# Turning the input to channels on VectorE instead of TensorE, with its norm moved into the weights and the rotation tables

## The chip, the cores and the metric

The kernel runs on one core of a Trainium2 chip. Its time is the device time of one execution in microseconds (us); the median of three runs is shown, and one execution was taken by the profiler. TensorE (PE) multiplies matrices into PSUM, VectorE (DVE), ScalarE (ACT) and GpSimd (POOL) work elementwise, SyncE (SP) issues nearly all DMAs. Each engine runs its own list of instructions in order, and the lists meet at semaphores.

## The reference

32 sequences of 512 tokens and 256 channels pass one layer of two halves:

```
x = x + layernorm(mixer(layernorm(x)))
x = x + layernorm(ffn(layernorm(x)))

mixer(u): q = rope(u @ W_q.T)                  # 256 -> 256, heads of 16 channels, rotated by position
          h = rmsnorm(q) ; z, xBC, dt = split(h @ W_zxbcdt.T)
          xBC = silu(causal_conv4(xBC)) ; state space scan over xBC, dt (8 heads of 64, state 128)
          y = rmsnorm((scan + D * x) * silu(z)) ; return y @ W_out.T + q
ffn(v):   shared gated MLP (512 hidden) + 16 experts of 64 hidden, 4 chosen per token by router
```

layernorm(x) is (x − mean) / sqrt(var + 1e-5), without weights. What matters here is the very first step: layernorm of the input, the product with W_q, and the rotation.

## The kernel before, in words

All products that need full precision are split: a float32 operand becomes a rounded high part and the low rest, and three matmuls (high x high, high x low, low x high) take the place of one. ACT makes the high parts (a copy that rounds), VectorE or POOL the low parts (original minus high).

The kernel is a pipeline over the 32 sequences. In one pass three sequences are in work: part "p" prepares the next one (norm, q, rotation, h by channel), part "a" does the mixer of the present one, part "f" the FFN of the one before, and a rest "g" finishes the one before that. The stages are `lead` (p alone), `first` (p and a), `iteration` (once without g, then 29 times in a loop), `tail`, `drain` and `last`. In each stage every engine has an order written out by hand, such as `rest(10); rest(11)` on POOL; PSUM banks are handed out by a `Plan`, which names for each bank who waits for its filling and who frees it. Part p has one bank (`ppb`), the mixer three (`apb`), the FFN two (`fpb`), and two more gather the output (`acc`).

Part p, half by half (s = 0, 1, two blocks of 128 tokens each), goes this way before the change. SP's `load_next` loads x[i] by tokens into xsP, which lies in the memory of hTh; it waits for hT_read, which PE signals in `project_z(3, 1)`. VectorE's `moments_px` (L1069) takes mean and variance. POOL's `norm_px` (L596) makes from them, by `norm_terms` (L585), the factor prstd = (var + eps)^−0.5 and the shift pnb = −mean x prstd. ACT's `norm_x` (L793) writes the normalised x to xn. PE's `x_by_channel` (L1465) transposes it into ppb, 4 transposes of 128x128 a half. ACT's `evac_xT` (L808) rounds it to xTh, and VectorE's `x_low` (L1073) subtracts xTh from the PSUM bank into xTl. PE's `project_q` (L1469) multiplies 12 matmuls of 256 columns. VectorE's `rope` (L1077) multiplies q by sin_t into xn and by cos_t into qrot; POOL's `rope_sum` (L600) adds the two. `norm_q`, `h_by_channel`, `h_high` and `h_low` follow, and hTh, hTl are read by the mixer's `project_z` and `project_x`.

Names that the prediction uses besides: `diagonal(c)` (PE, L1568), `chunk_y(c)` (VectorE, L1186; its signal y_ready is L1195), `gated(c)` (POOL, L625: xD and zs), `mask(c)` (POOL, on the decay rows that SP's `decay_rows(c)` loads into seg), the product of decay and CB (VectorE, L1166), S<-S,el (VectorE, L1177, in `new_state`), `combine(j)` and `rest(j)` (POOL, L649 and L656) for the FFN's hidden block j; `rest(j)` makes the low part of the block, and its signal (L660) is what PE's `down(j)` (L1612) waits for. `down(10)` and `down(11)` of a sequence stand at the head of the next pass on PE:

```python
project_z(0, 0); project_z(1, 0); ffn_by_channel(0); project_x(4); ffn_by_channel(1)
if g: down(10)
```

Of the kernel before, what the change touches and what calls it, by code (L numbers as in the profile page):

```python
# [33 lines left out]
def build(nc, x, wq_t, wzx_t, conv_w, conv_b, dt_bias, a_log, d_param, npw, ngw, wo_t,  # L34
# [6 lines left out]
    with ctx:  # L41
# [23 lines left out]
        hTh, xsP = with_alias("hTh", [P, KD, T], "xsP", [P, NT, D])  # L65

# [42 lines left out]
        cT = sb("cT", [P, E * NT])  # L109
# [4 lines left out]
        pre = th  # L114
# [37 lines left out]
        class Plan:  # L152
# [7 lines left out]
            def filled_count(self, part, engine, upto=None):  # L160
# [71 lines left out]
                    "yT1", "out0", "yo3", "yd3", "yT2", "yT3", "out1"),  # L232
                ("p", "DVE"): (
                    "xT0", "xT1")}, (4, 5, 0, 1, 2, 3)),
# [51 lines left out]
        class Way:  # L286
# [22 lines left out]
            "hT_read": ("SP", "p", 1, True), "xp_loaded": ("DVE", "p", 16, False),  # L309
            "px_moments": ("POOL", "p", 1, False), "px_norm": ("ACT", "p", 1, False),  # L310
            "xn_ready": ("PE", "p", 2, False), "p_for_ACT": ("ACT", "p", filled_count("p", "ACT"), False),
# [64 lines left out]
        s_low = [ctx.enter_context(nc.semaphore(f"w_low{n}")) for n in range(3 * KD + 3 + 3)]  # L376
        s_early = ctx.enter_context(nc.semaphore("early_consts_loaded"))
# [41 lines left out]
        SPLIT = [([(WQW[:], wq_t.rearrange("(k p) n -> p k n", p=P))], [(WQW[:], WQH[:], WQL[:], None)])]  # L419
# [41 lines left out]
        def _(sp):  # L461
# [75 lines left out]
            def lead():  # L537
                settle_p()

            def first(i):  # L540
                decay_store(); decay_rows(0); load_next(i + 1); decay_rows(1); decay_rows(2); decay_rows(3)
                keep_q(); load_x(i)
# [20 lines left out]
            load_next(0)  # L563
            load_consts()
# [10 lines left out]
        def _(pool):  # L575
# [19 lines left out]

            def norm_px():  # L596
                pool.wait_ge(sem["px_moments"], 1)
                norm_terms(pmv, pve, prstd, pnb, slice(0, NT), "px_norm")
# [101 lines left out]
            def lead():  # L700
                norm_px(); rope_sum(0); root_q(0); rope_sum(1); root_q(1)
# [3 lines left out]
            def first():  # L705
                mask(0); decayed(0); mask(1); decayed(1); norm_px(); gated(0); mask(2); decayed(2); mask(3)
                gated(1); gated(2); root_y(0); rope_sum(0); root_q(0); norm_mixed(0); gated(3); rope_sum(1)
                root_q(1); root_y(1); norm_x1(0); norm_mixed(1); norm_x1(1)
# [3 lines left out]
            def iteration(i, g=True):  # L712
# [7 lines left out]
                rope_sum(0); rest(7); norm_mixed(0); combine(8); gated(3); rest(8); root_q(0); combine(9)  # L720
                root_y(1); rope_sum(1); rest(9); root_q(1); norm_mixed(1); norm_x1(0); combine(10); norm_x1(1)
                combine(11); rest(10); rest(11)
# [36 lines left out]
        def _(act):  # L759
# [23 lines left out]
            def split_high(n):  # L783
                loads, pieces = SPLIT[n]
                act.wait_ge(w_loaded[n], 16 * len(loads))
# [999 lines left out]
```

## Time and profile before

| | us |
|---|---|
| median of three runs | 3100.74 (3092.09 to 3104.34) |
| the profiled execution | 3100.98 |
| its span, first to last instruction | 3099.3 |
| PE busy | 3020.9 (97%) |
| VectorE busy | 2378.1 (77%) |
| POOL busy | 2047.3 (66%) |
| ACT busy | 1912.2 (62%) |
| hardware DMA queue | 20.8% of 16 engines |

The span is what the device time is made of. An engine's busy share is an average over the whole span; how the engines wait for each other within one pass of the loop stands in the timelines, and the granted TensorE clock of the whole execution is 0.988 of full speed.

### The profile page before, as it was taken

How to read it: one execution, taken by the hardware profiler on the slowest of the kernel's cores; microseconds unless marked ns; L12 is line 12 of the kernel's file. 1: busy time of each engine (PE TensorE's matmuls, PEld its weight loads, DVE VectorE, ACT ScalarE, POOL GpSimd, SP SyncE). 2: the span in 40 equal slices, each digit the busy share in tenths (PEclk: the TensorE clock that was granted, in tenths of full speed). 3: DMA queues.
4: the chain of work that ended last, by engine and by line, in shares of the span. 5: the costliest groups of instructions: out<-in, count | busy, mean ns of one | idle time of the engine just before them, and what ended most of it. 6: DMA issues, size and time to landing. Idle time of an engine off the chain costs nothing.

```text
span 3099.3 us, 65999 instructions
## 1 busy us (share of the span) xinstructions
PE 3020.9 (97%) x21504; PEld 2600.8 (84%) x21504; DVE 2378.1 (77%) x5136; ACT 1912.2 (62%) x4117; POOL 2047.3 (66%) x2311
## 2 busy tenths in 40 slices
PE   5799999999999999999999999999999999999997
PEld 4688888888888888888888888888888888888876
DVE  5877887777887778787778777778777778777762
ACT  5566665666666666666566666556666566656562
POOL 2477666677666677666677666677666776666774
PEclk7999999999999999999999999999999999999998
DMA  3123222223222223222222222222222222222221
GB/s 126 42 70 90 75 82 62 68 68 89 75 75 68 68 68 89 75 66 69 70 74 82 79 68 62 65 88 78 79 68 61 68 89 77 80 62 68 68 83 42
DMA packets 153547, 227.36 MB, mean 73 GB/s; under 512 B 30624, under 2 KB 98976, under 8 KB 153504
## 3 DMA queue, kind: packets, MB, share of 16 engines
q1 hardware_dynamic: 136608, 210.05, 20.8%
q0 software_dynamic: 16896, 16.78, 3.8%
q8 instruction: 22, 0.36, 0.1%
q14 instruction: 21, 0.17, 0.0%
HBM read 174.87 MB, written 35.13 MB: 68 GB/s over the span
## 4 chain that ended last, share of the span: by engine, by line
PE 86%; POOL 7%; DVE 1%; issue 1%; DMA 1%; ACT 0%; SPq 0%; POOLq 0%; DVEq 0%; ACTq 0%
PE fpb L1443 32%; PE apb L1443 19%; PE acc L1623 16%; PE apb L1576 4%; PE apb L1452 4%; PE apb L1559 2%; PE ppb L1443 2%; PE apb L1566 2%; POOL hid L653 1%; PE ppb L1462 1%; POOL hidL L658 1%; PE fpb L1492 1%; PE fpb L1494 1%; PE apb L1546 1%; POOL xD L628 1%
## 5 line engine op out<-in xcount | busy, mean ns | idle before, releaser
L658 POOL TENSOR_TENSOR hidL<-hid,hidH 128x512 fp32r<-128x512 f32 x384 | 559.2, 1456 | 204.1 <-ACT hidH L913 196.2
L913 ACT CAST hidH<-hid 128x512 fp32r<-128x512 f32 x384 | 236.6, 616 | 422.0 <-POOL hid L653 312.7
L1129 DVE SCALAR_TENSOR_TENSOR xc<-apb,cw,xc 128x511 f32<-128x511 f32 (+2 forms) x576 | 428.0, 747 | 73.3 <-ACT xc L833 45.4
L1623 PE MATMUL acc<-WDH,hidH 128*128 128x256 f32 x1536 | 457.5, 298 | 5.9 <-POOLq L660 4.8
L1623 PE MATMUL acc<-WDL,hidH 128*128 128x256 f32 x1536 | 430.2, 280 | 0.0
L1623 PE MATMUL acc<-WDH,hidL 128*128 128x256 f32 x1536 | 430.2, 280 | 0.0
L653 POOL TENSOR_TENSOR hid<-hid,cb 128x512 f32<-128x512 f32 x256 | 347.5, 1357 | 40.2 <-DMA cb<-c_row 15.8
L1248 DVE TENSOR_TENSOR hid<-hid,fpb 128x512 f32<-128x512 f32 x384 | 260.2, 678 | 127.4 <-PE fpb L1443 114.6
L1443 PE MATMUL fpb<-fTh,UH 128*128 128x512 f32 x768 | 336.8, 439 | 0.0
L1443 PE MATMUL fpb<-fTh,GH 128*128 128x512 f32 x768 | 317.5, 413 | 0.0
L851 ACT ACTIVATE seg<-seg,acs 128x128 f32<-128x128 f32 x1024 | 313.4, 389 | 4.1 <-POOL seg L613 3.8
L1623 PEld LDWEIGHTS acc<-WDH,hidH 128*128 128x128 f32 x1536 | 289.7, 189 | 28.4 <-POOLq L660 12.9
L1443 PE MATMUL fpb<-fTh,GL 128*128 128x512 f32 x768 | 304.6, 397 | 0.0
L1443 PE MATMUL fpb<-fTl,GH 128*128 128x512 f32 x768 | 304.1, 396 | 0.0
L1443 PE MATMUL fpb<-fTh,UL 128*128 128x512 f32 x768 | 302.8, 394 | 0.0
L1443 PE MATMUL fpb<-fTl,UH 128*128 128x512 f32 x768 | 302.8, 394 | 0.0
L1623 PEld LDWEIGHTS acc<-WDL,hidH 128*128 128x128 f32 x1536 | 290.0, 189 | 12.8 <-issue 7.2
L902 ACT ACTIVATE hid<-fpb 128x512 f32<-128x512 f32 x384 | 228.0, 594 | 111.6 <-PE fpb L1443 61.6
L1623 PEld LDWEIGHTS acc<-WDH,hidL 128*128 128x128 f32 x1536 | 289.8, 189 | 0.0
L628 POOL TENSOR_TENSOR xD<-xD,xdt 128x512 f32<-128x512 f32 x128 | 210.0, 1641 | 21.0 <-DVEq L1195 20.8
L833 ACT ACTIVATE xc<-apb,cbv,cw 128x512 f32<-128x512 f32 x192 | 148.9, 776 | 109.9 <-PE apb L1443 65.0
L1166 DVE TENSOR_TENSOR seg<-seg,CBs 128x1024 f32<-128x1024 f32 x128 | 177.9, 1390 | 11.7 <-ACT seg L851 2.3
(191 smaller groups left out, 8544.6 us busy)
## 6 DMA issues: line engine op xcount, KB each, us to landing
seg<-acs_row SPq DMA_DIRECT2D x128, 512.0 KB, 4.3
cb<-c_row SPq DMA_DIRECT2D x512, 128.0 KB, 2.9
xsP<-in_x SPq DMA_DIRECT2D x32, 512.0 KB, 3.7
xc<-qrot SPq DMA_DIRECT2D x32, 512.0 KB, 3.4
xc<-in_x SPq DMA_DIRECT2D x32, 512.0 KB, 4.4
out<-xc SPq DMA_DIRECT2D x32, 512.0 KB, 2.9
out<-xn POOLq DMA_DIRECT2D x32, 512.0 KB, 6.1
ZL_loaded<-in_wzx_t SPq DMA_DIRECT2D x2, 512.0 KB, 4.6
```

Source lines behind the costliest of these rows:

```text
L628: own.do(G.tensor_tensor(xD[:, c % 2, :], xD[:, c % 2, :], xdt[:, c % 2, :], ALU.add))
L653: G.tensor_tensor(hid[:, j % 2, :], hid[:, j % 2, :], cb[:, r % 2, :], ALU.mult).then_inc(sem["routed_ready"], 1)
L658: own.do(G.tensor_tensor(hidL[:, j % 2, :], hid[:, j % 2, :], hidH[:, j % 2, :].bitcast(fp32), ALU.subtract))
L833: A.activation(xc[:, b, :], way.bank(f"xc{b}")[:], ACT.Identity, bias=cbv[:, b:b + 1], scale=cw[:, b, TAPS - 1:TAPS]).then_inc(sem["conv_f ...
L851: ins = A.activation(seg[:, c % 2, h, :], seg[:, c % 2, h, :], ACT.Exp, bias=acs[:, 0, c * HS + h:c * HS + h + 1])
L902: own.do(A.activation(hid[:, j % 2, :], way.bank(f"G{j}")[:], ACT.Silu))
L913: A.copy(hidH[:, j % 2, :], hid[:, j % 2, :]).then_inc(sem["hidden_high"], 1)
L1129: ins = V.scalar_tensor_tensor(xc[:, b, s:], src[:, 0:T - s], cw[:, b, TAPS - 1 - s:TAPS - s], xc[:, b, s:], ALU.mult, ALU.add)
L1166: V.tensor_tensor(seg[:, c % 2, :, :], seg[:, c % 2, :, :], CBs[:, c, :].unsqueeze(1).broadcast_to([P, HS, P]), ALU.mult).then_inc(sem["m_ ...
L1248: own.do(V.tensor_tensor(hid[:, j % 2, :], hid[:, j % 2, :], way.bank(f"U{j}")[:], ALU.mult))
L1443: ins = nc.tensor.matmul(dst, l, r, start=n == 0, stop=n == total - 1)
L1623: ins = nc.tensor.matmul(dst, l[:, w, tk], r[:, j, :], start=j == 0 and t % 2 == 0 and n == 0, stop=j == HB - 1 and n == 2, skip_group_che ...
```

## The change

x is loaded a second time, in blocks: xB (in the memory of hTl) gets, in each of 4 quarters of the partitions, 32 tokens by 64 channels side by side, so that VectorE's transpose of 32x32 blocks (`turn_x`) leaves xT with channels on partitions. The blocks put the channels on partitions in another order than before, so the query weights are loaded in that order too. The norm no longer acts on x: the mean is taken out of the query weights (in the lead PE sums their columns, `sum_columns`, and VectorE subtracts 1/256 of the sum, `centre_q`), and the factor prstd is multiplied by POOL into per-token tables cos_r and sin_r, which `rope` uses. ACT's `norm_x`, PE's `x_by_channel` and `evac_xT` go; `x_high` and `x_low` work from xT in SBUF. xT lies in the memory of xTl, into which `x_low` writes in place. `load_blocks` waits for hT_low_read, which ACT signals in `silu_z(3, 1)`. Two smaller edits: cT shares the memory of th, and some semaphore settlings on PE stand elsewhere.

The diff, cut to its core (PE's, ACT's and POOL's orders lose the calls of the removed functions; POOL's is otherwise the same; `first` has turn_x(0) behind moments_px() and turn_x(1) behind rope(0) as well, and `lead` has both with centre_q() between them):

```diff
+        hTl, xB = with_alias("hTl", [P, KD, T], "xB", [P, T // Q, KD * Q])
+        xTh, (xTl, xT) = sb("xTh", [P, KD, T // 2], f32r), with_alias("xTl", [P, KD, T // 2], "xT")
...
+            "hT_read": ("SP", "p", 1, True), "hT_low_read": ("SP", "p", 1, True),
+            "xb_loaded": ("DVE", "p", 16 * (P // Q), False), "xt_ready": ("ACT", "p", 2, False),
+            "xp_loaded": ("DVE", "p", 16, False),
+            "px_moments": ("POOL", "p", 1, False), "px_norm": ("DVE", "p", 1, False),
+            "xl_ready": ("PE", "p", 2, False), "p_for_ACT": ("ACT", "p", filled_count("p", "ACT"), False),
             "p_for_DVE": ("DVE", "p", filled_count("p", "DVE"), False),
             "p_out_ACT": ("PE", "p", freed_count("p", "ACT"), False),
-            "p_out_DVE": ("PE", "p", freed_count("p", "DVE"), False), "xh_ready": ("DVE", "p", 2, False),
-            "xn_free": ("ACT", "p", 1, 3), "q_kept": ("DVE", "p", 16, True),
+            "xh_ready": ("DVE", "p", 2, False),
+            "xn_free": ("DVE", "p", 1, 3), "q_kept": ("DVE", "p", 16, True),
...
-        SPLIT = [([(WQW[:], wq_t.rearrange("(k p) n -> p k n", p=P))], [(WQW[:], WQH[:], WQL[:], None)])]
+        SPLIT = [([(WQW[:, k, :], wq_t.rearrange("(q k r) n -> k q r n", k=KD, r=Q)[k]) for k in range(KD)], [(WQW[:], WQH[:], WQL[:], None)])]
...
+            def load_blocks(i):
+
+                sp.wait_ge(sem["hT_low_read"], 1)
+                blocks = x[i].rearrange("(b j) (q n) -> q j b n", j=Q, q=P // Q)
+                for q in range(P // Q):
+                    sp.dma_start(xB[q * Q:(q + 1) * Q, :, :], blocks[q]).then_inc(sem["xb_loaded"], 16)
...
             def iteration(i, g=True):
                 save_x1(i - 1); decay_store(); decay_rows(0); decay_rows(1); combine_store(); combine_rows(0)
-                load_next(i + 1); combine_rows(1); decay_rows(2); decay_rows(3); combine_rows(2); keep_q()
-                combine_rows(3); load_x(i); combine_rows(4); combine_rows(5); combine_rows(6); combine_rows(7)
+                load_next(i + 1); combine_rows(1); load_blocks(i + 1); decay_rows(2); decay_rows(3); combine_rows(2)
+                keep_q(); combine_rows(3); load_x(i); combine_rows(4); combine_rows(5); combine_rows(6)
+                combine_rows(7)
...
             def norm_px():
                 pool.wait_ge(sem["px_moments"], 1)
-                norm_terms(pmv, pve, prstd, pnb, slice(0, NT), "px_norm")
+                own.do(G.tensor_scalar(pve[:], pmv[:, :, 1], 1.0, EPS, ALU.mult, ALU.add))
+                own.do(G.tensor_tensor(prstd[:], pve[:], mhalf[:], ALU.pow))
+                by_row = prstd[:].unsqueeze(2)
+                G.tensor_tensor(cos_r[:], cos_t[:], by_row.broadcast_to([P, NT, HALF]), ALU.mult)
+                G.tensor_tensor(sin_r[:].rearrange("p t a f -> p t (a f)"), sin_t[:].rearrange("p t a f -> p t (a f)"),
+                                by_row.broadcast_to([P, NT, 2 * HALF]), ALU.mult).then_inc(sem["px_norm"], 1)
...
-            def norm_x(s):
-                act.wait_ge(sem["px_norm"], 1)
-                if s == 0:
-                    act.wait_ge(sem["xn_free"], 1)
-                for t in (2 * s, 2 * s + 1):
-                    ins = A.activation(xn[:, t, :], xsP[:, t, :], ACT.Identity, bias=pnb[:, t:t + 1],
-                                       scale=prstd[:, t:t + 1])
-                ins.then_inc(sem["xn_ready"], 1)
...
-            def evac_xT(s):
-                way.filled(act, "ACT", f"xT{s}")
-                A.copy(xTh[:], by_half(way.bank(f"xT{s}"))).then_inc(sem["xh_ready"], 1)
+            def x_high(s):
+                act.wait_ge(sem["xt_ready"], s + 1)
+                A.copy(xTh[:], xT[:]).then_inc(sem["xh_ready"], 1)
...
+                if c == NT - 1 and n == 1:
+                    act.sem_inc(sem["hT_low_read"], 1)
...
+            def centre_q():
+
+                dve.wait_ge(s_sums, 1)
+                for k in range(KD):
+                    ins = V.scalar_tensor_tensor(WQW[:, k, :], fpb[0][:, 0:D], -1.0 / D, WQW[:, k, :], ALU.mult, ALU.add)
+                ins.then_inc(s_centred, 1)
+
+            def turn_x(s):
+                if s == 0:
+                    dve.wait_ge(sem["xb_loaded"], 16 * (P // Q))
+                V.transpose(xT[:].rearrange("p k (b r) -> p k b r", r=Q),
+                            xB[:, s * T // (2 * Q):(s + 1) * T // (2 * Q), :].rearrange("p b (k r) -> p k b r", r=Q)
+                            ).then_inc(sem["xt_ready"], 1)
+
             def x_low(s):
                 dve.wait_ge(sem["xh_ready"], s + 1)
-                free("p", f"xT{s}", V.tensor_tensor(xTl[:], by_half(way.bank(f"xT{s}")), xTh[:].bitcast(fp32), ALU.subtract))
+                V.tensor_tensor(xTl[:], xT[:], xTh[:].bitcast(fp32), ALU.subtract).then_inc(sem["xl_ready"], 1)
 
             def rope(s):
                 way.filled(dve, "DVE", f"q{s}")
                 if s == 0:
+                    dve.wait_ge(sem["px_norm"], 1)
+                    dve.wait_ge(sem["xn_free"], 1)
                     dve.wait_ge(sem["q_kept"], 16)
                 b = way.bank(f"q{s}")
                 q = b[:].rearrange("p (t h a f) -> p t h a f", t=2, a=2, f=HALF)
                 o = xn[:, pair(s), :].rearrange("p t (h a f) -> p t h a f", a=2, f=HALF)
                 for a in range(2):
                     V.tensor_tensor(o[:, :, :, a, :], q[:, :, :, 1 - a, :],
-                                    sin_t[:, pair(s), a, :].unsqueeze(2).broadcast_to([P, 2, HEADS, HALF]), ALU.mult)
+                                    sin_r[:, pair(s), a, :].unsqueeze(2).broadcast_to([P, 2, HEADS, HALF]), ALU.mult)
                 V.tensor_tensor(qrot[:, pair(s), :].rearrange("p t (g f) -> p t g f", f=HALF),
                                 b[:].rearrange("p (t g f) -> p t g f", t=2, f=HALF),
-                                cos_t[:, pair(s), :].unsqueeze(2).broadcast_to([P, 2, 2 * HEADS, HALF]), ALU.mult
+                                cos_r[:, pair(s), :].unsqueeze(2).broadcast_to([P, 2, 2 * HEADS, HALF]), ALU.mult
                                 ).then_inc(sem["rope_ready"], 1)
...
+                dt_finish(); conv(0); up(0); conv(1); conv(2); route_scores(); evac_acs(); up(1); route_groups()
+                up(2); conv(3); route_experts(); up(3); times_dt(0); times_dt(1); decay_CB(0); up(4); new_state(0)
+                chunk_y(0); up(5); state_part(1); decay_CB(1); new_state(1); times_dt(2); chunk_y(1); moments_px()
+                turn_x(0); up(6); state_part(2); decay_CB(2); y_low(0); new_state(2); chunk_y(2); times_dt(3)
+                decay_CB(3); x_low(0); y_low(1); up(7); rope(0); turn_x(1); mixed_out(0); state_part(3); up(8)
+                chunk_y(3); y_low(2); x_low(1); add_x(0); up(9); y_low(3); rope(1); norm_q(0); mixed_out(1); up(10)
+                norm_q(1); h_low(0); add_x(1); h_low(1); up(11)
...
-            def x_by_channel(s):
-                pe.wait_ge(sem["xn_ready"], s + 1)
-                fill(f"xT{s}", half_transposes(slot(f"xT{s}"), lambda t: xn[:, 2 * s + t, :]))
+            def sum_columns():
+                pe.wait_ge(w_loaded[0], 16 * len(SPLIT[0][0]))
+                for k in range(KD):
+                    ins = nc.tensor.matmul(fpb[0][:, 0:D], ones[:], WQW[:, k, :], start=k == 0, stop=k == KD - 1)
+                ins.then_inc(s_sums, 1)
 
             def project_q(s):
                 b = slot(f"q{s}")
-                read_out(f"xT{s}")
+                pe.wait_ge(sem["xl_ready"], s + 1)
```

## Rows read from the trace of the kernel before

**Rows 1.** The page: busy us, share and instructions by engine; chain by engine.
```profile
PE 3020.9 (97%) x21504; PEld 2600.8 (84%) x21504; DVE 2378.1 (77%) x5136; ACT 1912.2 (62%) x4117; POOL 2047.3 (66%) x2311
...
PE 86%; POOL 7%; DVE 1%; issue 1%; DMA 1%; ACT 0%; SPq 0%; POOLq 0%; DVEq 0%; ACTq 0%
```

**Rows 2.** Timeline of SP's issues: start us, us, queue, line, output<-input.
```profile
1562.54 0.40 SPq L470 DMA_DIRECT2D xsP<-in_x  x1
...
1564.24 7.39 SPq L497 DMA_DIRECT2D seg<-acs_row  x2
...
1656.21 0.40 SPq L470 DMA_DIRECT2D xsP<-in_x  x1
```

**Rows 3.** The chain of waits in one pass: start us, us, engine, tile, line.
```profile
1583.60 0.44 PE ppb L1462 x4
...
1586.73 1.40 PE ppb L1443 x12
...
1595.46 0.44 PE ppb L1462 x4
...
1616.73 1.69 PE acc L1623 x12
```

**Rows 4.** Timeline of PE's weight loads at down(10); last, idle before and releaser.
```profile
1616.73 0.19 PEld L1623 LDWEIGHTS acc<-WDH,hidH 128*128 128x128 f32 x1 [0.28 <-POOLq L660]
```

**Rows 5.** Waits of PE's weight loads: us in total, times, longest.
```profile
PEld acc L1623 <- POOLq L660: 12.9, 27, 2.7
```

**Rows 6.** Timeline of POOL in the same pass (columns as in rows 4).
```profile
1564.62 1.27 POOL L628 TENSOR_TENSOR xD<-xD,xdt 128x512 f32<-128x512 f32 x1 [0.61 <-DVEq L1195]
...
1569.42 1.73 POOL L658 TENSOR_TENSOR hidL<-hid,hidH 128x512 fp32r<-128x512 f32 x1
1571.48 1.09 POOL L613 TENSOR_SCALAR_AFFINE_SELECT seg<-seg 128x1024 f32<-128x1024 f32 x1 [0.32 <-POOL hidL L658]
...
1573.54 1.29 POOL L658 TENSOR_TENSOR hidL<-hid,hidH 128x512 fp32r<-128x512 f32 x1
1575.11 0.19 POOL L587 TENSOR_SCALAR pnb<-pmv 128x4 f32<-128x4 f32 x1 [0.28 <-DVE pmv L1066]
...
1576.75 1.09 POOL L590 TENSOR_TENSOR pnb<-pnb,prstd 128x4 f32<-128x4 f32 x1
...
1583.51 2.31 POOL L628 TENSOR_TENSOR xD<-xD,xdt 128x512 f32<-128x512 f32 x1
...
1615.35 1.28 POOL L658 TENSOR_TENSOR hidL<-hid,hidH 128x512 fp32r<-128x512 f32 x1
```

**Rows 7.** Busy us by stretch: length, PE, PEld, DVE, ACT, POOL, PEclk, DMA, GB/s.
```profile
1564.60:1618.20 53.60, 53.51 (x415) 45.86 (x413) 38.82 (x77) 28.68 (x67) 48.80 (x56) 1.00 0.27 90
```

**Rows 8.** Timeline of VectorE in the same pass.
```profile
1568.25 1.76 DVE L1177 TENSOR_TENSOR S<-S,el 128x512 f32<-128x512 f32 x1
...
1573.08 1.41 DVE L1063 BATCH_NORM_STATS2 pst<-xsP 128x6 f32<-128x256 f32 x4 [0.24 <-DVE xdt L1190]
...
1584.70 0.69 DVE L1075 TENSOR_TENSOR xTl<-ppb,xTh 128x512 fp32r<-128x512 f32 x1
```

**Rows 9.** Groups by line and shape: busy us, mean ns | idle before, releasers.
```profile
L1304 DVE STREAM_TRANSPOSE cT<-eq 128x64 f32<-128x64 f32 x32 | 7.8, 245 | 1.1
...
L620 POOL TENSOR_TENSOR xdec<-xdt,ed 128x512 f32<-128x512 f32 x96 | 101.3, 1055 | 116.3 <-DVE xdt L1158 111.7 <-POOL zs L629 0.3
```

**Rows 10.** The page's DMA parts: packets, MB, share; issues, KB, us to landing.
```profile
q1 hardware_dynamic: 136608, 210.05, 20.8%
...
seg<-acs_row SPq DMA_DIRECT2D x128, 512.0 KB, 4.3
```

**Rows 11.** Half a microsecond behind the acs store (columns as in rows 7).
```profile
1544.00:1544.50 0.50, 0.50 (x3) 0.38 (x3) 0.38 (x3) 0.35 (x1) 0.00 (x0) 1.00 0.21 32
```

**Rows 12.** Timeline of the lead: SP's load of the query weights, PE's first query matmul.
```profile
1.57 0.49 SPq L465 DMA_DIRECT2D WQL_loaded<-in_wq_t  x1
...
12.20 0.55 PE L1443 MATMUL ppb<-WQH,xTh 128*128 128x256 f32 x1 [1.49 <-DVE xTl L1075]
```

More of the change, by code:

```diff
@@ L705, in first @@
             def first():
-                mask(0); decayed(0); mask(1); decayed(1); norm_px(); gated(0); mask(2); decayed(2); mask(3)
-                gated(1); gated(2); root_y(0); rope_sum(0); root_q(0); norm_mixed(0); gated(3); rope_sum(1)
-                root_q(1); root_y(1); norm_x1(0); norm_mixed(1); norm_x1(1)
+                mask(0); decayed(0); mask(1); decayed(1); norm_px(); gated(0); mask(2); decayed(2); mask(3); gated(1)
+                gated(2); root_y(0); rope_sum(0); root_q(0); norm_mixed(0); gated(3); rope_sum(1); root_q(1)
+                root_y(1); norm_x1(0); norm_mixed(1); norm_x1(1)
                 settle_p(); settle_a()
@@ L784, in split_high @@
                 loads, pieces = SPLIT[n]
-                act.wait_ge(w_loaded[n], 16 * len(loads))
+                if n == 0:
+                    act.wait_ge(s_centred, 1)
+                else:
+                    act.wait_ge(w_loaded[n], 16 * len(loads))
                 for src, hi, _, norm in pieces:
@@ L1329, in lead @@
                 begin("lead")
-                moments_px(); split_low(0); x_low(0); early_consts(); rope(0); x_low(1); norm_q(0); rope(1)
-                split_low(2); split_low(1); norm_q(1); h_low(0); h_low(1); negate_a()
+                moments_px(); turn_x(0); centre_q(); split_low(0); x_low(0); early_consts(); rope(0); turn_x(1)
+                x_low(1); norm_q(0); rope(1); split_low(2); split_low(1); norm_q(1); h_low(0); h_low(1); negate_a()
                 settle_p()
@@ L1677, in iteration @@
-                project_x(3); up(2); gate(3); down(0); settled("acc_free"); B_by_token(); project_z(2, 1)
-                gate(4); CB(); x_by_token(0); up(3); down(1); x_by_token(1); down(2)
-                up(4); gate(5); state(0); project_z(3, 1); diagonal(0); up(5)
-                from_state(1); state(1); down(3); x_by_token(2); gate(6); diagonal(1); from_state(2); up(6)
-                down(4); y_by_channel(0); gate(7); state(2); up(7); settled("xdec_ready"); diagonal(2)
-                x_by_token(3); down(5); settled("a_out_ACT"); project_out(0); x_by_channel(0); y_by_channel(1)
@@ L1683, in iteration @@
-                gate(8); from_state(3); project_q(0); project_out(1); down(6); up(8); y_by_channel(2)
-                diagonal(3); down(7); settled("m_ready"); x_by_channel(1); gate(9); settled("xn_ready")
-                project_out(2); up(9); y_by_channel(3); project_q(1); settled("yg_ready"); down(8)
-                settled("p_out_DVE"); project_out(3); gate(10); settled("a_out_DVE"); up(10); h_by_channel(0)
-                down(9); settled("p_out_ACT"); settled("hidden_split"); gate(11); settled("f_out_ACT")
@@ L1688, in iteration @@
-                h_by_channel(1); up(11); settled("f_out_DVE"); settled("qn_ready")
+                gate(1); up(1); project_z(0, 1); cumulate(); settled("ad_ready"); gate(2); project_z(1, 1)
+                project_x(3); up(2); gate(3); down(0); settled("acc_free"); B_by_token(); project_z(2, 1); gate(4)
+                CB(); x_by_token(0); up(3); down(1); x_by_token(1); down(2); up(4); gate(5); state(0); project_z(3, 1)
+                diagonal(0); up(5); from_state(1); state(1); down(3); x_by_token(2); gate(6); diagonal(1)
@@ new lines, in iteration @@
+                from_state(2); up(6); down(4); y_by_channel(0); gate(7); state(2); settled("xdec_ready"); up(7)
+                diagonal(2); x_by_token(3); settled("a_out_ACT"); down(5); project_out(0); y_by_channel(1); gate(8)
+                from_state(3); project_q(0); project_out(1); down(6); up(8); y_by_channel(2); diagonal(3)
+                settled("m_ready"); down(7); gate(9); project_out(2); up(9); y_by_channel(3); settled("yg_ready")
+                project_q(1); settled("xl_ready"); down(8); project_out(3); settled("a_out_DVE"); gate(10); up(10)
@@ L1689, in iteration @@
+                h_by_channel(0); settled("p_out_ACT"); down(9); settled("hidden_split"); gate(11)
+                settled("f_out_ACT"); h_by_channel(1); settled("qn_ready"); up(11); settled("f_out_DVE")
                 assert not open_
```

136 lines of the change are left out of this document (59 added, 77 removed).

## The prediction, made before the result was known

> **What bounds the kernel now.** The page comes first: PE is busy 97% of the span and is 86% of the chain that ended last [rows 1]. That looks like a kernel in which every TensorE instruction that goes is time won, and it is the trap of this case. So I went on to one pass of the loop, from one issue of the x load to the next: 1656.21 − 1562.54 = 93.67 us [rows 2]. There are 30 such passes (one before the loop, 29 in it).
>
> In the chain over that pass, a run of 12 matmuls of 256 columns takes 1.40 us, but the one of `down(10)` takes 1.69 [rows 3]. The weight loads say why: PE's queue stood 0.28 us at `down(10)` for POOL's line 660, the signal after `rest(10)`; the whole trace has 27 such waits [rows 4, 5]. `rest(10)` began at 1615.35, took 1.28 and ended 1616.63; `down(10)` began at 1616.73 [rows 3, 6]. Now back along POOL. It was last without work at 1564.62, when `gated(0)` waited 0.61 us for VectorE's line 1195 (chunk_y(0), right behind PE's diagonal(0)) [rows 6]. From there to `rest(10)` it runs its written order nearly without a gap: 48.80 us busy in 53.60 [rows 7], and what is missing is mostly the short pause behind each operation that waits for itself. So the pass has two limits that differ by 0.28 us: PE's own work, and a loop of PE (`down(10)` to diagonal(0)), POOL (`gated(0)` to `rest(10)`) and PE again. The second is the longer one.
>
> Part of POOL's length is VectorE's doing. VectorE's S<-S,el, with both inputs in SBUF, began at 1568.25 and took 1.76 us; POOL's next operation began at 1569.42 and took 1.73 where 1.28 is normal [rows 6, 8]. They took turns: VectorE stood until POOL's earlier operation was over, then POOL stood 0.45 for VectorE. The worst such case is POOL's xD, 2.31 [rows 6], that is 1.03 over normal, under VectorE's 128x1024 product. The present x_low, with one input in PSUM, took 0.69 at 1584.70 in the midst of that POOL operation [rows 6, 8]: no turn taken.
>
> **The change, part by part, for one pass.**
>
> *Removed on PE:* x_by_channel(0) and (1), 4 transposes and 0.44 us each [rows 3], 0.88 together. They stand at 1583.60 and 1595.46, both inside the stretch in which POOL sets the end. So they lengthen PE's wait at `down(10)` from 0.28 to 1.16 and bring nothing while POOL's stretch stays. Only with POOL out of the way would they count, with the 0.28: 1.16 a pass.
>
> *Removed on ACT:* norm_x twice, two activations of 128x256 each; and the evacuation of the transposes becomes a copy from SBUF of the same size. ACT is busy 62% [rows 1] and no wait of the POOL stretch is for it. Nothing.
>
> *x_low:* both inputs are now in SBUF, so it takes turns with POOL. Two a pass, both inside the stretch. From the row with the same size and inputs, POOL stands 0.45 for each: +0.90. Bounds: 0 each (it falls into one of POOL's pauses) to 1.03 each (the worst row), so 0 to 2.06. VectorE itself waits too: x_low(0) comes behind the decay product of chunk 3, finds POOL in `gated(2)`, and should end near 1587.9 instead of 1585.4; project_q(0), whose last matmuls end near 1588.1 in the chain [rows 3], then ends some 2 us late. PE has 1.16 us to spare and is left about 1 us behind: the same size as POOL's delay, beside it and not on top.
>
> *turn_x, twice:* block transposes of 128x512. The trace has them at 128x64, 0.245 us [rows 9]; with the 448 further columns at about 1.1 ns (x_low does 512 in 0.69) some 0.7 us each, at most 8 x 0.245 = 2.0. Both stand where VectorE has pauses behind them, and VectorE is at 77% [rows 1]. Whether they take turns with POOL no row shows, since POOL was idle at every one of the present ones that I looked at; BATCH_NORM_STATS2, also with one SBUF input, took 1.41 for four at 1573.08, while POOL's operation of 1573.54 kept its 1.29 [rows 6, 8]. I take 0; the other end is 0.45 each, +0.90.
> The Trainium skill (page "SBUF — State Buffer", section "Who interferes with whom") says that a VectorE instruction with at most one SBUF input does not contend with GpSimd outside the two-port modes; by that the term stays 0, against +0.90 if a transpose counts as such a mode, which no run here shows yet.
>
> *norm_px on POOL:* the two operations for the shift go (0.19, and the product at 1576.75), two table products come (128x32 and 128x64). The product took 1.09 because it stood for VectorE; that turn doesn't vanish, the next POOL operation gets it. So out 0.19 + 0.20, in about 0.25 + 0.30, between the 0.19 of a tiny operation [rows 6] and 1.05 of a 128x512 product with a broadcast operand [rows 9]: +0.17, bounds −0.9 (the turn does vanish) to +1.7.
>
> *The block load:* 4 DMAs of 128 KB in 256-byte pieces, 2048 pieces, on SP's queue ahead of the decay rows of chunk 2. SP's new wait (ACT reaching silu_z(3,1)) is met by then. The rows were issued at 1564.24 and land 4.3 us later, 1568.5; POOL's mask(2) takes them up at 1571.48 [rows 2, 6, 10]: 3.0 us of cover. The cheapest rate in the trace is that of the acs store, 128 pieces of 128 bytes in 0.21 of 0.5 us on 16 engines [rows 11], 13 ns a piece: 2048 x 13 / 16 = 1.7 us. The dearest is the mean packet of the queue, 20.8% x 16 x 3099.3 / 136608 = 75 ns [rows 10]: 9.7 us. The small pieces are nearer in size: I take 2 us, hidden; the other end is 6.7 us a pass.
> The Trainium skill (page "DMA: Bandwidth & Descriptors", section "Specifications") wants pieces of at least 512 bytes for line rate; as an estimate from its figures, half rate would be about 3 us for 512 KB, just the cover, so it leaves the sum where it is but shows how thin the cover is.
> turn_x(0) itself needs the blocks at 1574.9, behind the moments.
>
> *Elsewhere:* two more waits at rope are met long before; the merged buffers change no order. In the lead x is loaded twice and the query weights must be summed by PE and centred before they are split; the four issues take about 0.5 each (that of the query weights took 0.49), and the first query matmul at 12.20 moves by some 1.5 us [rows 12]; bounds 0 to 4. The first pass gains up to 0.88, since POOL is not full there.
>
> **The sum.** 0.90 + 0.17 = 1.07 a pass, 32 us in 30 passes, + 1.5 − 0.9 around them: +33. The profiled execution's own time is 3100.98 (span 3099.3), the median 3100.74, which is the same. Forecast: 3134. With the turns at 0.7 to 1.9 a pass, 3122 to 3159.
>
> **Rivals.**
> *PE's saving comes through.* Chain and busy share speak for it; the wait at `down(10)` against. It needs POOL's stretch to shrink by what its stalls for VectorE now cost, through another interleaving: up to 0.9 at the product above. 30 x 0.9 = 27 less: 3074.
> *Nothing moves.* x_low falls into POOL's pauses or the vanishing turn pays for it; PE's saving is lost in the longer wait. 3090 to 3116, middle 3102. For it: POOL has 4.8 us of pauses in the stretch. Against: each is a few tenths, and x_low(0) arrives just behind another turn.
> *The block load is late.* Each microsecond that the pieces need beyond 3.0 is one on mask(2), thus on POOL: at the 75 ns end 6.7 x 30 = 200 on top, 3335; at 30 ns (3.8 us) 24 on top, 3158. It decides from 23 ns a piece. Against it: the 13 ns row.
> That the change doesn't do what it says I see no sign of; the transposes leave PE in any case.
>
> **How the numbers follow.** Forecast 0.52, nothing moves 0.22, PE's saving 0.15, late load 0.11. About 0.5% (15 us) is what a measurement of this kernel can tell from no change. Faster by more: the PE rival and the lucky edge of "nothing moves", 0.17; within: 0.22; slower: 0.61. Forecast's own range 3122 to 3159; the 8-in-10 range takes in "nothing moves", turns of the transposes with POOL (+27), and part of a late load: 3086 to 3172.
>
> **What would show it.** A pass of about 94.7 us; VectorE's x_low at 1.1 to 1.9 us instead of 0.69; POOL still without a gap from `gated(0)` to `rest(10)`, over a stretch of 54.5 or more; PE's wait for line 660's signal at `down(10)` grown from 0.28, or one at project_q(0) for x_low. It is wrong if x_low stays at 0.69, if the pass is under 93.4, if mask(2) waits for its DMA, or if turn_x takes over 1 us.

## The result, and the profile after

The changed kernel took 3124.83 us (median of 4 runs, 3122.63 to 3127.6) where the kernel before took 3102.54 beside it (4 runs): ratio 1.0066, interval 1.0051 to 1.0081. So it is slower, by 22 us. The profiled execution of after spans 3125.9 us, 26.6 more than that of before; I use these two for the breakdown.

The page of after, busy time and chain by engine, against [rows 1]:

```profile
PE 2995.5 (96%) x21252; PEld 2561.7 (82%) x21252; DVE 2490.4 (80%) x5202; ACT 1857.4 (59%) x3989; POOL 2068.9 (66%) x2311
...
POOL 43%; PE 40%; DMA 5%; issue 4%; SPq 3%; DVE 1%; POOLq 0%; ACT 0%; DVEq 0%; ACTq 0%
```

PE lost 252 matmuls and 25.4 us of busy time, and the span grew all the same. The chain was PE for 86%, and it is now POOL for 43%: POOL's stretch sets the pass. What the change cost it doesn't say: it has the same shares in experiment 2, which is nearly as fast as the kernel before.

SP's issues in one pass of after, against [rows 2]:

```profile
1579.63 0.40 SPq L468 DMA_DIRECT2D xsP<-in_x  x1
...
1581.34 2.12 SPq L475 DMA_DIRECT2D xB<-in_x  x4
1583.56 5.17 SPq L502 DMA_DIRECT2D seg<-acs_row  x2
...
1673.65 0.40 SPq L468 DMA_DIRECT2D xsP<-in_x  x1
```

This pass is 94.02 us, one of the shorter ones. Measured in this way, the passes of before are of 93.28 or 93.67 us, mean 93.55; those of after run from 94.01 to 95.09, mean 94.31 (29 passes each, without the first). That is 0.76 x 29 = 22 of the 26.6 us. The first pass is 2.9 longer, the lead 0.9, the tail about 0.8.

VectorE in that pass, against [rows 8]:

```profile
1601.15 1.85 DVE L1192 TENSOR_TENSOR seg<-seg,CBs 128x1024 f32<-128x1024 f32 x1
1602.92 1.75 DVE L1099 TENSOR_TENSOR xTl<-xT,xTh 128x512 fp32r<-128x512 f32 x1
...
1607.72 0.70 DVE L1093 STREAM_TRANSPOSE xT<-xB 128x512 f32<-128x512 f32 x1
...
1613.76 0.69 DVE L1099 TENSOR_TENSOR xTl<-xT,xTh 128x512 fp32r<-128x512 f32 x1
```

POOL in the same pass, against [rows 6]:

```profile
1581.70 1.28 POOL L644 TENSOR_TENSOR xD<-xD,xdt 128x512 f32<-128x512 f32 x1 [0.48 <-DVEq L1221]
...
1588.57 1.09 POOL L629 TENSOR_SCALAR_AFFINE_SELECT seg<-seg 128x1024 f32<-128x1024 f32 x1 [0.32 <-DMA seg<-acs_row]
...
1592.21 0.19 POOL L609 TENSOR_SCALAR pve<-pmv 128x4 f32<-128x4 f32 x1 [0.28 <-DVE pmv L1076]
...
1593.60 0.24 POOL L612 TENSOR_TENSOR cos_r<-cos_t,prstd 128x32 f32<-128x32 f32 x1
1593.79 0.30 POOL L613 TENSOR_TENSOR sin_r<-sin_t,prstd 128x64 f32<-128x64 f32 x1
1594.04 1.10 POOL L629 TENSOR_SCALAR_AFFINE_SELECT seg<-seg 128x1024 f32<-128x1024 f32 x1
1595.10 2.25 POOL L644 TENSOR_TENSOR xD<-xD,xdt 128x512 f32<-128x512 f32 x1
1597.43 1.62 POOL L645 TENSOR_TENSOR zs<-zs,xD 128x512 f32<-128x512 f32 x1
...
1602.00 2.12 POOL L645 TENSOR_TENSOR zs<-zs,xD 128x512 f32<-128x512 f32 x1
1604.08 1.73 POOL L674 TENSOR_TENSOR hidL<-hid,hidH 128x512 fp32r<-128x512 f32 x1
...
1607.06 1.30 POOL L669 TENSOR_TENSOR hid<-hid,cb 128x512 f32<-128x512 f32 x1
...
1613.86 1.76 POOL L644 TENSOR_TENSOR xD<-xD,xdt 128x512 f32<-128x512 f32 x1
...
1633.10 1.29 POOL L674 TENSOR_TENSOR hidL<-hid,hidH 128x512 fp32r<-128x512 f32 x1
```

Read the two together. x_low(0) starts at 1602.92 and stands until POOL's `zs` ends at about 1604.1; then POOL's next operation takes 1.73 instead of 1.30. x_low(1) starts at 1613.76, 0.1 us ahead of POOL's `xD`, and has its turn first: 0.69, and `xD` takes 1.76 instead of 1.29. So in this pass each x_low costs POOL 0.43 to 0.47, and it is only the first that is itself late. Over all passes the operation of 1.29 or 1.30 that gives way to an x_low takes 1.61 to 1.84, so 0.3 to 0.55 more; x_low(1) was late itself (1.83) in 3 of the 29 passes. turn_x(1), by contrast, runs at 1607.72 in the midst of a POOL operation that keeps its 1.30.

PE's side: project_q(0) now waits for x_low, and `down(10)` still waits for `rest(10)`, which ends at 1633.10 + 1.29 = 1634.39, and follows it at once. PE's weight loads of the two:

```profile
1604.72 0.19 PEld L1469 LDWEIGHTS ppb<-WQH,xTh 128*128 128x128 f32 x1 [1.97 <-DVE xTl L1099]
...
1634.49 0.19 PEld L1651 LDWEIGHTS acc<-WDH,hidH 128*128 128x128 f32 x1 [0.38 <-POOLq L676]
```

Waits over the whole of after (total us, times, longest), against [rows 5]:

```profile
PEld ppb L1469 <- DVE xTl L1099: 50.9, 31, 2.0
POOL seg L629 <- DMA seg<-acs_row: 46.8, 27, 30.5
...
PEld acc L1651 <- POOLq L676: 23.8, 50, 2.6
```

### The profile page after: what moved, and what is told of

Read it like the earlier page. It is cut to its first block, busy times and chain, and to the rows that moved or that the text cites. A ratio compares the mean times of both kernels' runs of the same rounds, so it can differ in the third digit from the quotient of the medians.

```text
span 3125.9 us, 65794 instructions
## 1 busy us (share of the span) xinstructions
PE 2995.5 (96%) x21252; PEld 2561.7 (82%) x21252; DVE 2490.4 (80%) x5202; ACT 1857.4 (59%) x3989; POOL 2068.9 (66%) x2311
## 3 DMA queue, kind: packets, MB, share of 16 engines
q1 hardware_dynamic: 204184, 226.84, 23.2%
## 4 chain that ended last, share of the span: by engine, by line
POOL 43%; PE 40%; DMA 5%; issue 4%; SPq 3%; DVE 1%; POOLq 0%; ACT 0%; DVEq 0%; ACTq 0%
PE fpb L1469 16%; PE apb L1469 11%; POOL hidL L674 8%; POOL hid L669 8%; PE acc L1651 8%; POOL xD L644 5%; POOL zs L645 5%; DMA seg<-acs_row 4%; POOL rstd L597 3%; POOL qrot L618 2%; POOL seg L629 2%; POOL ry L602 1%; POOL rq L602 1%; PE apb L1478 1%; SPq L475 1%
## 5 line engine op out<-in xcount | busy, mean ns | idle before, releaser
L1192 DVE TENSOR_TENSOR seg<-seg,CBs 128x1024 f32<-128x1024 f32 x128 | 204.9, 1600 | 11.3 <-ACT seg L861 1.6
```

Source lines behind the costliest of these rows:

```text
L1192: V.tensor_tensor(seg[:, c % 2, :, :], seg[:, c % 2, :, :], CBs[:, c, :].unsqueeze(1).broadcast_to([P, HS, P]), ALU.mult).then_inc(sem["m_ ...
```

## The experiments

All ratios are to the kernel before, run beside it on the same chip; a pass length is the mean of the 29 passes behind the first in the profiled execution. The edits are shortened: `...` marks a cut, and what stands behind `#` or in plain words tells an edit instead of quoting it.

**1. The turns alone, added to the kernel before (e1_before_two_sbuf).**
```
- free("p", f"xT{s}", V.tensor_tensor(xTl[:], by_half(way.bank(f"xT{s}")), xTh[:].bitcast(fp32), ALU.subtract))
+ free("p", f"xT{s}", V.tensor_tensor(xTl[:], xn[:, pair(s), :], xTh[:].bitcast(fp32), ALU.subtract))
```


> The kernel before, with one thing changed: x_low takes its first input from SBUF (xn, the tokens-by-channel x, which is ready there) instead of the PSUM bank of the transposes; the low parts of x are therefore wrong. PE's transposes, norm_x, the tables and the loads are as before. Theory (x_low with two SBUF inputs takes turns with POOL, and project_q(0) waits for it): most of the change's loss is here, x_low(0) at 1.6 to 1.9 us, pass 94.0 to 94.5, total +15 to +27 us over before. Rival (the block load's late rows at mask(2), or the two table products on POOL, are the loss): no more than +5 us.

Measured: 3123.45 against 3096.78, ratio 1.0085 (1.0071 to 1.0099), +27 us; passes of 94.33. One operand's place in one instruction costs as much as the whole change. The DVE group and PE's two waits in one pass of this kernel:

```profile
L1075 DVE TENSOR_TENSOR xTl<-xn,xTh 128x512 fp32r<-128x512 f32 x64 | 75.3, 1177 | 31.2 <-ACT xTh L810 30.4
```

```profile
1601.27 0.19 PEld L1443 LDWEIGHTS ppb<-WQH,xTh 128*128 128x128 f32 x1 [0.58 <-DVE xTl L1075]
...
1632.18 0.19 PEld L1623 LDWEIGHTS acc<-WDH,hidH 128*128 128x128 f32 x1 [0.52 <-POOLq L660]
```

PE loses 0.58 at project_q(0) in that pass, and at `down(10)` it still waits for POOL, 0.52 instead of 0.28. So POOL's delay is the longer of the two: by the passes it is 0.81 (94.33 less the 93.52 of experiment 3, where POOL sets the pass), or the 0.58 that PE lost and the 0.24 that it waits besides.

**2. The turns alone, taken out of the changed kernel (e2_after_psum).**
```
- V.transpose(xT[:].rearrange("p k (b r) -> p k b r", r=Q),
+ V.transpose(by_half(ppb[0]).rearrange("p k (b r) -> p k b r", r=Q),
...
- A.copy(xTh[:], xT[:]).then_inc(sem["xh_ready"], 1)
+ A.copy(xTh[:], by_half(ppb[0])).then_inc(sem["xh_ready"], 1)
...
- V.tensor_tensor(xTl[:], xT[:], xTh[:].bitcast(fp32), ALU.subtract).then_inc(sem["xl_ready"], 1)
+ V.tensor_tensor(xTl[:], by_half(ppb[0]), xTh[:].bitcast(fp32), ALU.subtract).then_inc(sem["xl_ready"], 1)
...
+ # rope(s): own.do() around the last product, then dve.sem_inc(sem["rope_ready"], 1)
```


> The changed kernel, with VectorE's transposed x written to the PSUM bank that PE's transposes had used, so that x_high and x_low read it there: x_low has one SBUF input again. rope(s) gets one wait for its own last product, since the next transposes write the same bank. All else as in the changed kernel. Theory: x_low back at about 0.7 us, no wait at project_q(0), pass 93.4 to 93.7, total within 5 us of before (3098 to 3108): PE's 0.88 us stay lost as long as POOL's stretch sets the pass. Rival 1 (the loss is the block load or the tables): still 3115 to 3125. Rival 2 (with x_low out of the way PE's saving comes through): 3075 to 3090.

Measured: 3102.73 against 3096.78, ratio 1.0019 (1.0010 to 1.0028); passes of 93.57. x_low is back at 0.68 (groups by line), and PE's wait for POOL is longer (waits):

```profile
L1093 DVE STREAM_TRANSPOSE ppb<-xB 128x512 f32<-128x512 f32 x64 | 45.5, 711 | 4.9 <-DMA xB<-in_x 0.2
L1099 DVE TENSOR_TENSOR xTl<-ppb,xTh 128x512 fp32r<-128x512 f32 x64 | 43.7, 682 | 2.3 <-ACT xTh L820 2.0
```

```profile
PEld acc L1651 <- POOLq L676: 31.6, 53, 2.6
...
PEld ppb L1469 <- DVE xTl L1099: 18.8, 31, 0.9
```

The slowdown falls to less than a third. PE's saving doesn't come through: it is in these two waits, the first 12.9 us in [rows 5]. That the second stays, with 0.6 us a pass, I had not expected. I read it so: x_low is short again, but it stands behind VectorE's decay product as before, and PE comes to project_q(0) sooner, without x_by_channel(0). With experiment 1 this settles the main cause from both sides, and both rivals fall; what is left of the slowdown is for experiment 5.

**3. PE's saving alone (e3_before_few_transposes).**
```
- x_by_channel(0) ... x_by_channel(1)                    # 4 transposes each
+ x_by_channel(0, 0) ... x_by_channel(1, 0)              # 1 transpose each, in the loop
```


> The kernel before, with x_by_channel in the loop cut from 4 transposes to 1 (three quarters of the bank keep old values, so the query projection is wrong in the loop): 6 transposes of 0.11 us a pass leave PE and nothing else changes. Theory (POOL's stretch from gated(0) to rest(10) sets the pass): PE's wait at down(10) grows by about 0.6 us and the total stays within 4 us of before. Rival (PE's own work sets the pass, as its 97% busy share suggests): 29 x 0.66 = 19 us less.

Measured: 3099.36 against 3096.78, ratio 1.0005 (0.9995 to 1.0014). Nothing is gained, with passes of 93.52. Most of the saving is now in waits for POOL's line 660, 27.6 us in 66 times instead of 12.9 in 27 [rows 5]. One of them, at `down(10)` in one pass, and their sum:

```profile
1526.07 0.19 PEld L1626 LDWEIGHTS acc<-WDH,hidH 128*128 128x128 f32 x1 [0.54 <-POOLq L660]
```

```profile
PEld acc L1626 <- POOLq L660: 27.6, 66, 2.7
```

An engine that is busy 97% was given less to do, and it waits.

**4. The block load behind the decay rows (e4_after_late_blocks).**
```
- load_blocks(i + 1); decay_rows(2); decay_rows(3); combine_rows(2)
+ decay_rows(2); decay_rows(3); load_blocks(i + 1); combine_rows(2)
```


> The changed kernel, with the block load issued behind the decay rows of chunks 2 and 3 instead of ahead of them. Theory: mask(2)'s wait for its rows (0.3 us in many passes) goes, worth 0 to 8 us of the 22, so 3115 to 3125; the blocks still come ahead of turn_x(0). Rival (the late rows are the main loss): back to 3100 to 3106.

Measured: 3188.78, ratio 1.0288 (1.0274 to 1.0302). A miss of mine: I had overlooked that the second half of the rows waits on SP for a buffer, and the blocks behind it with it. The transpose then stands for them 3 us a pass (wait of this kernel):

```profile
DVE xT L1093 <- DMA xB<-in_x: 97.3, 31, 3.9
```

**5. Rows of chunk 2 first, with x in PSUM (e7_after_psum_rows_first).**
```
- load_blocks(i + 1); decay_rows(2); decay_rows(3)
+ decay_rows(2); load_blocks(i + 1); decay_rows(3)
```


> The changed kernel with x in PSUM, and with the block load between the two halves of the decay rows: rows of chunk 2, blocks, rows of chunk 3. Rows of chunk 3 wait for a buffer for some 5 us anyway, and the run with the blocks behind both lost its 64 us at turn_x(0), which waited 3.1 us a pass for them. Theory (with x in PSUM the passes are of two lengths, 93.3 and 93.8 to 94.1, by mask(2)'s wait for its rows): mask(2) no longer waits, the long passes go, 5 to 9 us less than with x in PSUM alone, so 3092 to 3098. Rival (the long passes come from something else): no change.

Measured: 3096.94 against 3094.06, ratio 1.0009 (1.0000 to 1.0018). Next to experiment 2 the totals alone don't part the two (the intervals meet), but the passes do: 93.27 to 93.48, mean 93.33, and none of the long ones. mask(2)'s wait goes from 50.4 us in 29 times (experiment 2) to:

```profile
POOL seg L629 <- DMA seg<-acs_row: 36.5, 5, 30.5
```

**6. A shorter loop by order: down(10) later on PE (e5, e6, e8).**
```
- down(10); project_z(2, 0); project_x(5); down(11); logits(0); logits(1)
+ project_z(2, 0); down(10); project_x(5); logits(0); logits(1); down(11)
```


> The kernel before, with PE's order alone changed: down(10) stands behind project_z(2,0) and down(11) behind logits(1), each about 1 to 3 us later. Theory (the pass is the loop of PE from down(10) to diagonal(0), POOL from gated(0) to rest(10)): the loop gets shorter by what PE does ahead of down(10), PE's wait for line 660 goes, and what is left is PE's own work: 0.28 us a pass less, -8 us (-12 to 0). Rival (POOL's norm_out and ACT's final_norm, which wait for down(11), hold up what follows them): +10 to +60 us.

> The changed kernel with x in PSUM (as in the run with that alone) and with the same later places for down(10) and down(11). Theory: with POOL's loop cut, PE's saving of 0.88 us a pass comes through: against that order in the kernel before, 20 to 27 us less, so 3060 to 3075 where before is 3097. Rival 1 (the transposes' 0.88 us are lost elsewhere, for example at project_q(0), which now waits for VectorE's chain): no difference to that order in the kernel before. Rival 2 (down(11) late holds up norm_out): slower than before.

> All three: x in PSUM, rows of chunk 2 ahead of the blocks, down(10) and down(11) later. Theory: the fastest of the four, 3055 to 3070, 30 to 40 us under before. Rival (PE's order isn't what holds): as with the rows alone.

Measured: ratios 1.0125 (1.0109 to 1.0140) on the kernel before, 1.0180 (1.0166 to 1.0194) with x in PSUM, 1.0158 (1.0144 to 1.0172) with the rows first as well. My theory of the loop, as I had it, failed: in e5 the waits for line 660 fell from 12.9 to 7.0 us, and a longer one came. The new wait in e5, PE's project_z(2,0) for a bank that ACT's silu_z(0,0) frees (total us, times, longest):

```profile
PEld apb L1443 <- ACT zs L861: 55.0, 30, 1.9
```

It isn't the rival that I had named (norm_out).

**7. A shorter loop by order: rest(10) ahead of combine(11) on POOL (e9, e10, e11).**
```
- combine(11); rest(10); rest(11)
+ rest(10); combine(11); rest(11)
```


> The kernel before, with POOL's order alone changed: rest(10) stands ahead of combine(11) instead of behind it, so the signal for down(10) comes 1.3 us earlier; POOL does the same work, and rest(11) comes about 1 us later (down(11) has about that much to spare). Theory (the loop from down(10) to diagonal(0) on PE and from gated(0) to rest(10) on POOL sets the pass): the loop is 1.3 us shorter, the 0.28 us of PE's wait go, then PE's own work sets the pass: -8 us (-12 to -4). Rival (POOL does not set the pass): 0. Rival (rest(11) late at down(11)): +10 to +30.

> The changed kernel with x in PSUM, the rows of chunk 2 ahead of the blocks, and rest(10) ahead of combine(11). Theory: with the loop 1.3 us shorter, PE's wait of 0.8 us a pass for line 676 goes and PE's saved transposes come through: pass 92.4 to 92.7, 3062 to 3078 where before is 3095; against the kernel before with the same order 12 to 24 us less. Rival (another loop of the same length stands behind it, or project_q(0)'s wait for x_low takes it): 3086 to 3095, no less than the kernel before with the same order.

> The changed kernel as it is (x in SBUF, blocks ahead of the rows), with rest(10) ahead of combine(11). Theory: POOL's turns no longer matter at down(10), but x_low's own delay holds project_q(0) up by 2.0 us a pass on PE, so only the 0.5 us of waits for line 676 go: 3103 to 3118 where before is 3095 and the changed kernel 3117. Rival (the loss is all on POOL): as far down as with x in PSUM and the same order.

Measured: 1.0178 (1.0164 to 1.0192) on the kernel before, 1.0202 (1.0188 to 1.0216) with x in PSUM and rows first, 1.0280 (1.0266 to 1.0295) on the changed kernel. All three miss, and the trace of e9 shows the second way from POOL to PE. PE's weight load, then ACT:

```profile
1652.07 0.19 PEld L1443 LDWEIGHTS apb<-ZH,hTh 128*128 128x128 f32 x1 [2.14 <-ACT zs L861]
```

```profile
1649.27 0.62 ACT L913 CAST hidH<-hid 128x512 fp32r<-128x512 f32 x1 [2.07 <-POOL hid L653]
1650.97 0.78 ACT L833 ACTIVATE xc<-apb,cbv,cw 128x512 f32<-128x512 f32 x1 [1.08 <-ACTq L415]
1651.65 0.65 ACT L861 ACTIVATE zs<-apb 128x256 f32<-128x256 f32 x2
```

combine(11) on POOL came later, so ACT's round_hidden(11), which rounds that block and is the last of the pass on ACT, waited 2.07 us for it, and behind it in ACT's order stand conv_first(4) and silu_z(0,0) of the next pass, whose bank project_z(2,0) needs. In the kernel before the same `zs` begins at 1617.87, and `down(10)` ends at 1616.73 + 1.69 = 1618.42 [rows 3]: this way was just behind the other.

```profile
1617.87 0.65 ACT L861 ACTIVATE zs<-apb 128x256 f32<-128x256 f32 x2
```

POOL's stretch has two exits to PE at nearly the same time, and a change of order moves one of them only. With x in SBUF this order takes 23 us more than with x in PSUM and the rows first (of which the rows may be some 7, by the passes of experiments 2 and 5). My theory was that only x_low's own delay of PE is left there. The runs don't show that: PE's wait for `zs` is as long in e11 as in e10 (65.7 and 66.6 us), so POOL's turns, which delay combine(11) too, can be the loss as well.

**8. Less work on POOL (e12_pool_relieved).**
```
+ VectorE: pve = var + EPS behind the moments; POOL keeps only prstd = pve ** -0.5
+ ACT: tab_r[:, t, :] = tab_t[:, t, :] * prstd[:, t]   # 4 activations of 128x24, in a pause
+ norm_mixed: shift = mean * rstd; hold_shift: held = -shift   # a sign product less, twice
+ ACT: evac_y(0); x_high(0); tables(); exp_seg(3)      VectorE: x_low(0) ahead of times_dt(3)
```


> The changed kernel with x in PSUM and the rows of chunk 2 ahead of the blocks, and now less work in POOL's stretch itself, so that both of its exits to PE (rest(10) to down(10), and combine(11) by ACT's round_hidden(11) and silu_z(0,0) to the bank of project_z(2,0)) come earlier: x's EPS is added on VectorE and the scaled tables are made by ACT in a pause (0.19 + 0.28 and 0.24 + 0.29 us off POOL), and norm_mixed's two sign products go, by a sign in hold_shift (2 x 0.26): 1.5 us a pass. x_high(0) moves into the same pause of ACT, x_low(0) ahead of times_dt(3), where VectorE waits 1.15 us, so project_q(0) should not wait for it. Theory: PE's waits for line 676 and for x_low go (0.8 and 0.8 us a pass in the run with the rows first), and the saved transposes come through: pass 91.7 to 92.7 (less than the 93.4 that the kernel before would have without its wait), 3047 to 3077 where before is 3097. Rival (yet another loop or contention stands right behind, as in the two reorderings): 3085 to 3100.

Measured: 3084.70 against 3105.89, ratio 0.9931 (0.9918 to 0.9945): 21 us faster than the kernel before, the fastest version here. Passes of 92.84, just outside the expected 91.7 to 92.7. Chain by engine, and the waits that remain:

```profile
PE 79%; DVE 12%; issue 3%; POOL 1%; DMA 0%; DVEq 0%; ACT 0%; SPq 0%; POOLq 0%; ACTq 0%
```

```profile
PE apb L1614 <- DVE seg L1202: 26.9, 32, 2.5
...
PEld acc L1661 <- POOLq L674: 7.9, 9, 2.7
...
PEld ppb L1479 <- DVE xTl L1109: 0.3, 1, 0.3
```

POOL left the chain, and both waits are nearly gone. The pass is 0.28 below what the kernel before could reach without its waits for POOL: 93.55 less 12.9 / 30 = 0.43 is 93.12. How much of PE's saved 0.88 us is in that 0.28 the run doesn't show. A new wait takes 0.8 a pass, that of diagonal's matmuls for VectorE's decay product, 26.9 us in 32 times (3.0 in 2 in the kernel before); and the part of the loop from rest(10) to the next gated(0) is 0.26 shorter than in the kernel before, as in other kernels made from the changed one (see *The sum* below). Whether x_low(0)'s new place or the other moves brought the wait on, I didn't take apart: several moves were made at once.

## Why the prediction was right, point by point

*The bound.* Right: PE's busy share and its 86% of the chain hid a POOL limit that is 0.28 us longer than PE's own [rows 4 to 6], and experiment 3 shows it without the change. What I missed is the second exit, by combine(11), ACT and silu_z(0,0). It need not alter the forecast, since the turns delay both; it did spoil experiments 6 and 7.

*x_low's turns.* Predicted 0.45 of POOL each, 0.90 a pass; in the pass shown 0.43 and 0.47. x_low(0) took 1.75 us (1.1 to 1.9 forecast). I had both instances late; x_low(1) mostly isn't, as it came ahead of POOL's operation, and POOL paid all the same. Where x_low(0) comes under an `xD` that is itself late it costs less, 0.3 (`zs` 1.62 instead of 1.29, in the loop of experiment 1 and some passes of after). And not all of it is added to the stretch: in the pass shown the decay product's own turn costs POOL 0.83, at `zs` (2.12), where it had cost 1.03 at `xD`. What is left of the 0.90 stands in the sum below.

*project_q(0).* Predicted some 2 us late; it waits 1.97. "Beside POOL's delay and not on top" held: in the pass shown PE has to wait 0.38 more for POOL at `down(10)`.

*norm_px.* Predicted +0.17 (0.16 by its own terms), with the turn of the shift product passed on to the next operation. From pve to mask(3) it got shorter, 2.67 (1575.11 to 1577.78) to 1.83 us (1592.21 to 1594.04), and `xD` behind it went from 1.71 to 2.25, `zs` from 1.30 to 1.62: -0.84 and +0.86. That is the step read best: the turn moved, it didn't vanish. The rows of before, behind the product at 1576.75 of [rows 6]:

```profile
1577.78 1.09 POOL L613 TENSOR_SCALAR_AFFINE_SELECT seg<-seg 128x1024 f32<-128x1024 f32 x1
1578.85 1.71 POOL L628 TENSOR_TENSOR xD<-xD,xdt 128x512 f32<-128x512 f32 x1
1580.64 1.30 POOL L629 TENSOR_TENSOR zs<-zs,xD 128x512 f32<-128x512 f32 x1
```

*The sum.* POOL's stretch, gated(0) to the end of rest(10), is 1634.39 - 1581.70 = 52.69 in the pass shown, against 52.01 in [rows 6]: +0.68. But this pass is one of the shortest. Over the 29 passes the stretch is 51.64 to 52.03 in before, mean 51.91, and 52.69 to 53.75 in after, mean 52.94: +1.03, where 1.07 was predicted. That it came so near is in part luck. By the same means the turns are 0.71 (after less the 52.23 of experiment 2; 0.76 by experiment 1's 52.67 less 51.91) instead of 0.90, the late rows 0.26 (52.23 less the 51.97 of experiment 5) instead of nothing, and norm_px with all the rest 0.06 instead of 0.17.

What the prediction had no term for is the other part of the loop, from rest(10) by PE's `down(10)` to the next gated(0). It fell from 41.65 to 41.34 a pass, 9 us in 30 passes, and that is most of why it is +22 (medians) and not +33. Busy times by engine (columns of [rows 7]), first before, then after:

```profile
1616.63:1658.29 41.66, 41.62 (x272) 36.33 (x272) 35.05 (x85) 31.44 (x65) 16.38 (x19) 1.00 0.23 52
```

```profile
1634.39:1675.72 41.33, 41.23 (x271) 36.16 (x272) 35.01 (x86) 31.36 (x65) 16.41 (x18) 1.00 0.22 51
```

PE makes the same weight loads at the same granted clock, busy nearly all the time, in 0.3 us less. The kernels made from the changed one have this part short in experiments 2, 5 and 8 (41.34, 41.35, 41.39), those made from the kernel before don't in 1 and 3 (41.66, 41.65). The cause stays open: some semaphore settlings on PE stand elsewhere in the changed kernel, and no run took them back.

*turn_x.* Predicted 0.7 us and no turns; measured 690 ns in the mean of 64, 676 to 711, with POOL busy or not. The Trainium skill (page "SBUF — State Buffer", section "Who interferes with whom") says that outside the two-port modes a VectorE instruction with at most one SBUF input does not contend with GpSimd, and that one with two contends with a GpSimd instruction that reads SBUF. x_low agrees with that on both counts (682 ns in the mean with one input in PSUM in experiment 2, 1224 with both in SBUF). The groups of after:

```profile
L1099 DVE TENSOR_TENSOR xTl<-xT,xTh 128x512 fp32r<-128x512 f32 x64 | 78.3, 1224 | 3.4 <-ACT xTh L820 2.7
L1093 DVE STREAM_TRANSPOSE xT<-xB 128x512 f32<-128x512 f32 x64 | 44.2, 690 | 0.3 <-DMA xB<-in_x 0.3
```

*The block load.* Predicted 2 us, under 3.0 us of cover. The queue's share grew from 20.8% [rows 10] to 23.2% for 67576 more packets:

```profile
q1 hardware_dynamic: 204184, 226.84, 23.2%
```

(0.232 x 3125.9 - 0.208 x 3099.3) x 16 / 67576 = 19 ns a packet, so 2.4 us for the 2048 of a pass, below the 23 ns from which it would decide. What I left out is the issuing: SP is 2.12 us over the four, so it issues the rows 3.93 us behind the x load (1583.56 - 1579.63) and not 1.70 [rows 2]; this alone takes 2.2 of the 3.0 us of cover. And "wrong if mask(2) waits for its DMA" did come about: 46.8 us in 27 times against 35.4 in 4, of which some 30 are one wait at the start in either kernel. In the pass shown this wait of 0.32 stands in the place of the pause of 0.32 behind the operation before [rows 6], so it costs nothing; in others it costs some tenths, and experiment 5 shows the size, 0.24 us in the mean pass, measured with x in PSUM. So of the rival of the late load a part came about beside the forecast.

*Around the loop.* Predicted +1.5 in the lead and -0.9 in the first pass. The first query matmul moved from 12.20 [rows 12] to 15.15, twice what I had, because PE's column sums wait 10.16 us for the query weights:

```profile
10.16 2.07 PE L1494 MATMUL fpb<-WQL_loaded,ones 128*128 128x256 f32 x4 [10.16 <-DMA WQL_loaded<-in_wq_t]
...
15.15 0.55 PE L1469 MATMUL ppb<-WQH,xTh 128*128 128x256 f32 x1 [2.92 <-DVE xTl L1099]
```

By the next x load only 0.94 of it is left (59.52 against 58.58). The first pass wasn't shorter but 2.9 longer; yet other executions of barely altered copies of the kernel before had 102.3 to 105.5 for it, so this can't be put down to the change.

## What to carry to other kernels

A busy share of 97% does not say that an engine sets the time: look for the short wait that recurs once a pass, and follow it back. Give the inputs of an elementwise operation beside a full POOL one PSUM place if one is free: moving one input to SBUF cost 0.8 us a pass here (experiment 1), and writing the transposes to PSUM took 0.7 back (experiment 2). And a loop through a second engine may have several exits; here it got shorter by work taken off that engine (experiment 8, with other moves beside it), not by moving one exit (experiments 6 and 7).

## What the runs showed of the hardware that I had not expected

VectorE's block transpose of 128x512 fp32 writes PSUM nearly as fast as SBUF (711 and 690 ns). And an x_low with both inputs in SBUF costs a busy POOL something whichever of the two came first: 0.3 to 0.45 us where POOL's operation was already running (1.61 to 1.74 us instead of 1.29 for the next), 0.45 to 0.55 where x_low came first (1.73 to 1.84). VectorE's own loss is between nothing (0.69) and 1.1 us (1.75, at most 1.83).
